# The last expert layer's up products in three fp32r passes over split weights, with turned shared products

## What was changed

The up weights of the routed experts are kept as two fp32r parts: `HIGH` (a rounded copy, made by ScalarE for experts 0 to 3 and by GpSimd for 4 to 7) and the rest, which VectorE writes over the loaded weights. A product is then three fp32r matmuls (`mm3`: high by high, high by low, low by high). `HIGH` lies over buffers that are used only earlier; other small buffers lie over each other and over `XN` and `STAGE`. The turned rows are split by ScalarE and VectorE. Down products stay fp32. The shared up weights are loaded and split on GpSimd during the attention before. The shared up products are turned: weights are stationary and 512 tokens move, so that the hidden rows come out turned and go to the down products without turns; two pairs of PSUM banks alternate. Weight loads of experts 1 to 4 wait for shared products, those of 5 to 7 stand behind the store of the shared result. Each expert now gets at least one tile. The diff, cut to its core (the removed buffer declarations stand again in the kernel above):

```diff
+                    else:
+                        @block.sync
+                        def _(sp):
+                            next_shared["load"](sp)
...
+                        if next_shared:
+                            next_shared["halve"](pool)
...
+        def shared_weights(ctx, PARTS):
+            RAW = sbuf(ctx, "RAW", [P, KD * 2 * HID3])
+            loaded, halves = sem(ctx, "shared_loaded"), sem(ctx, "shared_halves")
+            def load(sp):
+                sp.dma_start(RAW[:, :], A["f3_w"][E3][:, 0:KD * 2 * HID3]).then_inc(loaded, 16)
+                sp.wait_ge(loaded, 16)
+            def halve(pool):
+                pool.wait_ge(loaded, 16)
+                pool.tensor_copy(PARTS[0], RAW[:, :]).then_inc(halves, 1)
+                pool.wait_ge(halves, 1)
+                pool.tensor_tensor(PARTS[1], RAW[:, :], PARTS[0].bitcast(F32), ALU.subtract).then_inc(halves, 1)
+            return dict(load=load, halve=halve)
...
+        def routed(gate, WS, XN_AT, STAGE_AT):
...
-                W = sbuf(ctx, "W", [P, E + 1, WIDTH])
+                WU = sbuf(ctx, "WU", [P, E, UPW], F32R)
+                WDN = sbuf(ctx, "WDN", [P, E, WIDTH - UPW])
+                WD = sbuf(ctx, "WD", [P, WIDTH - UPW])
+                HIGH_AT = (nc.sbuf_base + 31) // 32 * 32
+                HIGH = sbuf(ctx, "HIGH", [P, E * UPW + T * 4], F32R)
+                def over(at, *buffers):
+                    made = []
+                    for name, shape, dt in buffers:
+                        made.append(nc.alloc_sbuf_tensor_at(phase[0] + name, shape, dt, offset=at))
+                        at += (math.prod(shape[1:]) * 4 + 31) // 32 * 32
+                    return made
+                PR, CMP, BYRANK, WEIGHTS, PAST, SLOTS, BASE, BEFORE, TRIF = over(
+                    HIGH_AT + 4 * UPW, ("PR", [P, 4, T, E], F32), ("CMP", [P, 2, T * E * E], F32), ("BYRANK", [P, 2, T, E], F32), ("WEIGHTS", [P, 2, T, E], F32),
+                    ("PAST", [P, NT, E], F32), ("SLOTS", [P, T, E], F32), ("BASE", [P, E, E], F32), ("BEFORE", [P, E * E], F32), ("TRIF", [P, P], F32))
+                *XT, HIDDEN, XE = over(HIGH_AT + 4 * 2 * UPW, ("XT_hi", [P, KD, B * S], F32R), ("XT_lo", [P, KD, B * S], F32R),
+                                       ("HIDDEN", [P, T, HALF], F32), ("XE", [P, 2, T, ROW], F32))
+                HG, HF, YB = over(XN_AT, ("HG", [P, HID3], F32), ("HF", [P, HID3], F32), ("YB", [P, 3, D], F32))
+                HT, XB, *XTB = over(STAGE_AT, ("HT", [P, 2, HID3], F32), ("XB", [P, NB, ROW], F32), ("XTB_hi", [P, 2, D], F32R), ("XTB_lo", [P, 2, D], F32R))
...
+                xt_hi, xt_lo = sem(ctx, "xt_hi"), sem(ctx, "xt_lo")
...
-                w_in, shared_in = sem(ctx, "w_in"), sem(ctx, "shared_in")
+                w_in, shared_in = [sem(ctx, f"w_in_{e}") for e in range(E)], sem(ctx, "shared_in")
+                w_high, w_high_late, w_low, x_hi = (sem(ctx, s) for s in ("w_high", "w_high_late", "w_low", "x_hi"))
...
+                FIRST = 4
+                PAIRS = ((GU[:, 0, :], GU[:, 1, :]), (HP[:, :], XP[:, :]))
...
-                        sp.dma_start(W[:, E, :], A["f3_w"][E]).then_inc(shared_in, 16)
-                        for e in range(E):
-                            sp.dma_start(W[:, e, :], A["f3_w"][e]).then_inc(w_in, 16)
+                        sp.dma_start(WD[:, :], A["f3_w"][E][:, UPW:WIDTH]).then_inc(shared_in, 16)
+                        def expert(e):
+                            sp.dma_start(WU[:, e, :].bitcast(F32), A["f3_w"][e][:, 0:UPW]).then_inc(w_in[e], 16)
+                            sp.dma_start(WDN[:, e, :], A["f3_w"][e][:, UPW:WIDTH]).then_inc(w_in[e], 16)
+                        for e in range(FIRST + 1):
+                            if e > 0:
+                                sp.wait_ge(up_done, 2 * e - 1)
+                            expert(e)
...
+                        sp.wait_ge(up_done, T)
...
+                                for e in range(FIRST + 1, E):
+                                    expert(e)
...
+                        for j in range(4):
+                            pool.wait_ge(xt_b if j % 2 else xt_a, j // 2 + 1)
+                            pool.wait_ge(xt_hi, j + 1)
+                            pool.tensor_tensor(XT[1][:, j % 2, half(j)], XTF[:, j % 2, half(j)], XT[0][:, j % 2, half(j)].bitcast(F32), ALU.subtract).then_inc(xt_lo, 1)
...
+                        def high(e):
+                            pool.wait_ge(w_in[e], 32)
+                            pool.tensor_copy(HIGH[:, e * UPW:(e + 1) * UPW], WU[:, e, :].bitcast(F32)).then_inc(w_high_late, 1)
+                        pool.wait_ge(down_done, T)
+                        high(FIRST)
+                        pool.wait_ge(scattered, 16 * 2 * T)
...
+                            if FIRST + 1 + i < E:
+                                high(FIRST + 1 + i)
...
-                        for j in (0, 2):
+                        for j in range(4):
...
-                            act.activation(XTF[:, 0, half(j)], NBANK[j], ACT.Copy).then_inc(xt_a, 1)
+                            if j % 2 == 0:
+                                act.activation(XTF[:, 0, half(j)], NBANK[j], ACT.Copy).then_inc(xt_a, 1)
+                            else:
+                                act.wait_ge(xt_b, j // 2 + 1)
+                            act.activation(XT[0][:, j % 2, half(j)], NBANK[j], ACT.Copy).then_inc(xt_hi, 1)
...
-                            act.activation(HG[:, :], GU[:, 0, :], ACT.Silu).then_inc(silu_done, 1)
+                            act.activation(HG[:, :], PAIRS[n % 2][0] if n < T else GU[:, 0, :], ACT.Silu).then_inc(silu_done, 1)
...
-                            act.wait_ge(h_turned, n + 1)
-                            if n >= 2:
+                            act.wait_ge(h_turned, n - T + 1)
+                            if n < T + 2:
+                                act.wait_ge(down_done, T)
+                            else:
...
-                        for n in range(ITEMS):
+                        def high(e):
+                            act.wait_ge(w_in[e], 32)
+                            act.activation(HIGH[:, e * UPW:(e + 1) * UPW], WU[:, e, :].bitcast(F32), ACT.Copy).then_inc(w_high, 1)
+                        def x_high(n):
+                            act.wait_ge(x_turned, n - T + 1)
+                            if n >= T + 2:
+                                act.wait_ge(up_done, n - 1)
+                            act.activation(XTB[0][:, n % 2, :], XP[:, 0:D], ACT.Copy).then_inc(x_hi, 1)
+                        act.wait_ge(xt_lo, 4)
+                        for s in range(T):
+                            silu(s)
+                            if s == 0:
+                                act.activation(XE[:, 1, :, 0:D], XE[:, 0, :, 0:D], ACT.Copy).then_inc(copied, 1)
+                            if s == 1:
+                                high(0)
+                        act.wait_ge(experts_ready, 1)
+                        for e in range(1, FIRST):
+                            high(e)
+                        x_high(T)
+                        for n in range(T, ITEMS):
...
+                            if n + 1 < ITEMS:
+                                x_high(n + 1)
...
-                            if n == 0:
-                                act.activation(XE[:, 1, :, 0:D], XE[:, 0, :, 0:D], ACT.Copy).then_inc(copied, 1)
...
-                            did(dve.tensor_scalar(TE[:, 2, :], TE[:, 1, :], MAGIC, None, ALU.subtract))
+                            did(dve.tensor_scalar(TE[:, 2, :], TE[:, 1, :], MAGIC, 1.0, ALU.subtract, ALU.max))
...
+                        def shared_full(s):
+                            dve.wait_ge(silu_done, s + 1)
+                            dve.tensor_tensor(HIDDEN[:, s, :], PAIRS[s % 2][1], HG[:, :], ALU.mult).then_inc(h_full, 1)
...
-                            if n > 0:
-                                dve.wait_ge(h_turned, n)
+                            if n > T:
+                                dve.wait_ge(h_turned, n - T)
...
-                        def x_copy(n):
-                            dve.wait_ge(x_turned, n - T + 1)
-                            if n >= T + 2:
-                                dve.wait_ge(up_done, n - 1)
-                            dve.tensor_copy(XTB[:, n % 2, :], XP[:, 0:D]).then_inc(x_out, 1)
+                        def low(e):
+                            if e < FIRST:
+                                dve.wait_ge(w_high, e + 1)
+                            else:
+                                dve.wait_ge(w_high_late, e - FIRST + 1)
+                            dve.tensor_tensor(WU[:, e, :], WU[:, e, :].bitcast(F32), HIGH[:, e * UPW:(e + 1) * UPW].bitcast(F32), ALU.subtract).then_inc(w_low, 1)
+                        def x_low(n):
+                            dve.wait_ge(x_hi, n - T + 1)
+                            dve.tensor_tensor(XTB[1][:, n % 2, :], XP[:, 0:D], XTB[0][:, n % 2, :].bitcast(F32), ALU.subtract).then_inc(x_out, 1)
...
```

(147 more changed lines are left out.)

## What the kernel has to compute

```python
E = 8
K = 2
H = 256
I = 512
...
shared_out = _silu_and_mul(x @ shared_gate_up) @ shared_down
router_logits = x @ gate_w
probs = jax.nn.softmax(router_logits, axis=-1)
topk_w, topk_i = lax.top_k(probs, K)
topk_w = topk_w / jnp.sum(topk_w, axis=-1, keepdims=True)
combine = jnp.sum(jax.nn.one_hot(topk_i, E, dtype=x.dtype) * topk_w[..., None], axis=1)

def body(acc, we):
    wg, wd, cw = we
    h = _silu_and_mul(x @ wg) @ wd
    return (acc + cw[:, None] * h, None)
```

## Where the time went without the edit

| What | us |
|---|---|
| Time, median of 3 runs (lowest, highest) | 988.2 (984.89, 990.96) |
| Profiled execution: its time, its span | 998.41, 996.6 |
| TensorE busy (matmul) in the span | 914.4 |
| Shared part, 796 to 851: TensorE busy, granted clock | 47.17 of 55, 0.90 |
| Routed part, 851 to 986: TensorE busy, granted clock | 135.00 of 135, 1.00 |
| Same stretch: VectorE, ScalarE, GpSimd busy | 35.37, 26.86, 32.71 |
| Load of one expert's weights (1,536 KB), issue to landing | 6.4 |

### Its profile

How to read it: one execution, slowest core, us unless ns; L and a number is a source line. 1 busy time by engine, 2 the same in 40 slices (tenths; PEclk the granted TensorE clock), 3 DMA queues, 4 the chain that set the end, 5 groups by cost and what they waited for, 6 DMA issues and landing times. The chain is left out here.

```text
span 996.6 us, 15037 instructions
## 1 busy us (share of the span) xinstructions
PE 914.4 (92%) x4939; PEld 687.3 (69%) x4954; DVE 566.6 (57%) x1061; ACT 345.6 (35%) x612; POOL 427.6 (43%) x337
## 2 busy tenths in 40 slices
PE   7999998988799999999959979898799797999997
PEld 4899996976566666667749957686478554566664
DVE  6788886659243434442478987677877441222221
ACT  3454543410133333433425436343154321112121
POOL 5787873030377887876422230630360015122223
PEclk9999999989899999998979999999999998999999
DMA  8321110049356436454520010100000394122211
GB/s 309 131 87 49 45 45 1 2 143 408 123 94 142 84 71 156 80 78 100 167 84 2 1 38 1 38 1 1 12 0 1 117 428 147 54 44 42 36 35 11
DMA packets 38595, 84.84 MB, mean 85 GB/s; under 512 B 9741, under 2 KB 27533, under 8 KB 36014
## 3 DMA queue, kind: packets, MB, share of 16 engines
q1 hardware_dynamic: 22062, 64.56, 18.4%
q0 software_dynamic: 16176, 19.31, 11.5%
q10 hardware_dynamic: 288, 0.07, 0.0%
HBM read 71.23 MB, written 20.68 MB: 92 GB/s over the span
## 5 line engine op out<-in xcount | busy, mean ns | idle before, releaser
L2569 PE MATMUL ffn_GU<-ffn_W,ffn_XTB 128*128 x252 | 91.4, 486 | 3.9 <-DVE ffn_XTB L2472 3.0
L1865 POOL DMA_INDIRECT out_x<-ffn_YB,ffn_XB x23 | 35.8, 1557 | 120.8 <-DVE ffn_YB L1993 118.4
L2044 PE MATMUL ffn_GU<-ffn_W,ffn_XTB 128*128 x184 | 85.0, 605 | 0.0
L2456 DVE TENSOR_TENSOR ffn_GB<-ffn_GU,ffn_BIAS 128x352 f32<-128x352 f32 x63 | 33.0, 524 | 90.7 <-PE ffn_GU L2569 72.6
L2274 POOL DMA_INDIRECT kept_MARKED<-scratch_rows,kept_IDX x63 | 62.2, 987 | 52.1 <-DMA scratch_rows<-ffn_WEIGHT 33.2
L2569 PEld LDWEIGHTS ffn_GU<-ffn_W,ffn_XTB 128*128 128x128 f32 x252 | 43.6, 191 | 37.1 <-issue 23.2
L2071 PE MATMUL ffn_DN<-ffn_W,ffn_HT 128*128 (+1 forms) x248 | 60.3, 387 | 7.1 <-ACT ffn_HT L1888 7.1
L2600 PE MATMUL ffn_DN<-ffn_W,ffn_HT 96*128 x252 | 64.8, 379 | 0.0
L1982 DVE COPY ffn_XTB<-ffn_XP 128x256 f32<-128x256 f32 x23 | 9.7, 424 | 86.3 <-PE ffn_XP L2053 86.3
L2044 PEld LDWEIGHTS ffn_GU<-ffn_W,ffn_XTB 128*128 128x128 f32 x184 | 33.1, 189 | 35.9 <-issue 33.4
L2071 PEld LDWEIGHTS ffn_DN<-ffn_W,ffn_HT 128*128 128x128 f32 x248 | 46.3, 195 | 16.2 <-ACT ffn_HT L1888 7.2
(11 more groups left out here) (528 smaller groups left out, 2487.7 us busy)
## 6 DMA issues: line engine op xcount, KB each, us to landing
ffn_W<-in_f_w SPq DMA_DIRECT2D x9, 1536.0 KB, 6.4
ffn_W<-in_f_w SPq DMA_DIRECT2D x16, 608.0 KB, 18.2
attn_W<-in_L_pairs SPq DMA_DIRECT2D x7, 1088.0 KB, 5.0
scratch_rows<-in_rows_empty SPq DMA_DIRECT2D x1, 2967.0 KB, 13.8
ffn_XB<-scratch_rows SPq DMA_DIRECT2D x23, 129.0 KB, 2.0
ffn_BIAS<-in_f_bias SPq DMA_DIRECT2D x1, 2816.0 KB, 15.4
kept_STAGE<-in_f_w SPq DMA_DIRECT2D x1, 2048.0 KB, 7.8
kept_NEXT<-in_L_pairs SPq DMA_DIRECT2D x2, 768.0 KB, 6.7
```

The costliest lines, as they stand in the source:

```text
L1865: pool.indirect_dma_start(out[:, :], bass.IndirectOffsetOnAxis(ap=XB[:, i % NB, D:D + 1].bitcast(I32), axis=0), YB[:, i % 3, :], None, bou ...
L2044: last = pe.matmul(GU[:, m, :], x, weights(e, k * 2 * HID3 + m * HID3, HID3), start=k == 0, stop=k == KD - 1)
L2456: dve.tensor_tensor(GB[:, n % 2, :], GU[:, n % 2, 0:2 * HID], BIAS[:, bass.ds(e * (2 * HID), 2 * HID)], ALU.add).then_inc(biased, 1)
L2569: last = pe.matmul(GU[:, n % 2, 0:2 * HID], XTB[:, i % 2, k * P:(k + 1) * P], flat[:, bass.ds(e * WIDTH0 + k * 2 * HID, 2 * HID)], start=k ...
```

## Expected

TensorE was taken to bound the last layer: 19.6 us from routed tiles plus 17.5 us from the shared part, less 4 us of waits, is 33 us off 988, so 955 us, 8 in 10 between 946 and 966.

## Measured

The kernel now needs 2.6% less time.

The changed kernel takes 962.9 us (median of 4; 961.0 to 966.1) where the kernel before, beside it, takes 989.5 us: ratio 0.974, 95% interval 0.970 to 0.979, some 27 us less. The forecast was 955 us, 946 to 966. Six more runs of the changed kernel later gave a median of 961.9 us, ratio 0.973 (0.970 to 0.976).

The account below looks back on a forecast made before the run.

Parts of the forecast that it names:

- The routed pitch: Last layer's routed tiles: four passes become three in four products, 0.85 us less, pitch 5.96 to 5.1 us, 19.6 us over 23 tiles.
- price of about 0.21 us: Cost of one TensorE pass, from a 512-column fp32 record holding two passes (592 ns) and an fp32r record holding one (389 ns).
- The shared part: Eight shared tiles ahead of the routed ones: the first routed up starts near 834 for 851.5, 17.5 us less.
- first routed product at 834 us: End of the shared part: TensorE through near 833, first scattered rows back by 833, so first routed up near 834.
- The waits and the lower clock: In the eight shared tiles before the change: some 10 us of their some 55 us are waits and a lower granted clock.
- The sum of 33 us: Whole gain: 19.6 us routed plus 17.5 us shared minus 4 us of waits, giving 955 us.
- Waits for the late experts: Experts 5 to 7, loaded behind the store and copied by GpSimd before its additions: 4 us of waits in VectorE and TensorE.
- fewer passes: Shared up products at the head: 96 passes taking 20.5 us, 27.3 before.
- the turns that went: Shared tiles: the turns of the hidden rows go, 8 x 0.48 = 3.8 us.
- The scatter: Shared part: takes 20 us, can start about 8 us earlier, near 810, with the first rows back by 833.
- The strongest way to the other side: Splitting weights holds eight experts' first tiles 5 us each (40 us), scatter keeps its end: 995 us; chance of slower 0.02.

## Looking back

### Why the prediction was right, and where its sum was not

The time of 962.9 us lies inside 946 to 966 us and the direction was forecast at 0.96. It lies near the upper end, though: 27 us were gained and 33 forecast. The main cause of the gain is TensorE's work in the 23 routed tiles, three passes for four in each up product: the routed part went from 145.3 us to 126.7 and 127.5 us in two profiles. The rest came from the head of the layer, all that runs ahead of the first routed product: 59.4 us before, 49.9 and 48.1 us after. Of these 9.5 to 11.3 us, 9.5 are the change; the other 1.8 us are the clock, which in the shorter one stood at half for 3.4 us and in the other two for 6.8 us.

- **The routed pitch: near in sum, by two errors that partly cancel.** The forecast was 0.85 us a tile (19.6 us in all), one pass of 0.21 us less in each of four products. Measured: 0.77 us a tile, 17.8 to 18.6 us with the end. An fp32r pass of 512 columns is not a quarter of an fp32 product. Passes start 0.233 us apart, a product takes 0.70 us for 0.86, and the step from fp32 to three passes alone is 0.62 us a tile: with the routed products alone put back into fp32 the pitch was 5.82 us for 5.20 and the routed part took 141.4 us for 126.7; with a fourth fp32r pass it took 148.1 us. The forecast's price of about 0.21 us rests on the difference of two record durations, 592 and 389 ns; starts of neighbouring fp32r matmuls in the same profile, in an earlier attention, already stood 0.23 us apart. The other 0.15 us a tile was not forecast. It is the move of the register read off the path: put into the kernel before alone, it took the pitch from 5.97 to 5.82 us and the routed part from 145.3 to 141.5 us. That it filled part of the gap was luck. The Trainium skill ("FP8 and Floating Point Precision", TensorE Precision Notes) says that true FP32 takes four passes through the array. The trace agrees: an fp32 product is 0.86 us, four times 0.215. The Trainium skill ("TensorE: Matmul & The Clock Gate", Wait — 56ns, not 53.3ns?) gives 215.7 ns from start to start for 512 columns at the full clock; the quarter of an fp32 product here agrees, but the fp32r passes measured 233 ns, and for them the measurement decides.
- **The shared part: mis-sized, 17.5 us forecast and 9.5 to 11.3 measured.** The forecast for the changed kernel was near: first routed product at 834 us, which is 47.7 us behind the layer's start in the profile it was made from. Measured were 49.9 and 48.1 us; that the start stood at 832.5 us is no better hit, since the layer began 3.7 us earlier in that profile. The step that failed is the base, the 851.5 us it was subtracted from. That profiled execution held a stall that the kernel does not usually have: VectorE and ScalarE idle for 7.1 and 10.7 us behind work that had ended, TensorE dry for 6.35 us and then at half clock. A second profile of the same kernel had the head of the layer at 59.4 us for 65.2, and the routed tiles equal to 0.2 us. The waits and the lower clock, "some 10 us" in the forecast's words, were in large part this stall. What stopped the two engines stays open.
- **A difference from one execution, subtracted from the median of others.** The profiled execution took 998.4 us, outside the 984.9 to 991.0 of the other times. The sum of 33 us was taken off 988. Against the profile it came from, the layer became 33.7 us shorter; that this is so near is luck too, since the layer had the stall in it, and the forecast took off 4 us of waits that never came. One question was missing: is the profiled time within the range of the times? If not, find the excess before using the stretch that holds it.
- **Waits for the late experts: 4 us forecast, 0 and 0.3 us measured.** The pitch of 5.20 us holds from the second routed tile on, and TensorE waits for nothing from there to the last tile. In a second profile one tile began 0.3 us late, behind a subtraction of VectorE that took 4.09 us for 2.28. The weights of experts 5 to 7 came in time.
- **The cost at the seam was not in the sum.** With the routed weights not split, the head took 46.8 us for 48.1 at the same clock: 1.3 us for the high and low parts of the first experts.
- **The head's own terms.** With the turned products in fp32 the head took 53.2 us (964.4 us in all), so fewer passes are worth 5.1 us there at the same clock, for some 7 in the forecast. The other 4.4 us of the head's 9.5 (an estimate from these windows) are not split by a run: the turns that went (3.8 us in the forecast), the wait of 1.6 to 1.9 us for the shared weights, and that of 1.2 us for the first scattered rows, against a new wait of 1.2 us before the first routed product. The scatter started 10.4 us earlier after the layer's start (21.6 for 32.0 us), for 8 forecast, and nothing waited for it. With the shared weights loaded and split inside the layer the head took 56.2 us (968.2 us in all): doing it early spares 6 to 8 us that the split would have cost, and is no gain against a kernel that splits nothing.

The strongest way to the other side, splitting that holds each expert's first tile for 5 us, did not happen: no tile from the second on began more than 0.3 us late. VectorE was busy for 48.6 us of the 126.7 and GpSimd for 44.7.

### What to carry to other kernels

Read a matmul's rate from the starts of neighbouring records of the same kind, never from a difference of durations of two kinds: three fp32r passes bought 18% of an fp32 product here (0.86 to 0.70 us), and four lost 9%. Before subtracting anything from a profile, hold its own time against the other times, and if it lies outside, look for one long idle stretch with a releaser that had long ended. Compare two stretches only where the granted clock was the same: one more spell of 3.4 us at half clock is 1.8 us here. A register read in front of dynamically addressed matmuls cost 0.15 us a tile in a loop that looked full; read it one tile early, behind work that is queued.

### What the runs showed of the hardware

- A pass of 512 fp32r columns with its own weight load: 0.233 us from start to start at the full clock, 0.43 us at half; an fp32 product of 512 columns: 0.86 us, two records 0.43 us apart. Matmuls of 512 bf16 columns, also with a weight load each, start 0.216 us apart (12 in 2.75 us, the last lasting 0.38). So a weight load with every pass is not by itself the reason for 0.233 us; what is, no run shows.

```profile
779.13 2.47 PEld L155 LDWEIGHTS attn_TR<-WARM 128*128 128x128 bf16 x12
779.34 2.75 PE L155 MATMUL attn_TR<-WARM 128*128 128x512 bf16 x12
```

- A register read right before the matmuls that use it: 0.15 us a tile, 3.2 us from the first of 23 tiles to the last, though the page shows no idle time for it. Some 0.10 us of it is in the first record of the group, 0.69 us long for 0.59.
- The granted clock fell to half about 7 to 8 us after the layer's start in every profile but that with the late shared load, where it fell after 3 us. The spell took 6.8 us in three profiles of the kernel before and its variant; in code that is the same up to there, it took 6.8 us in one profile of the changed kernel and 3.4 us in the next.
- Kernels with the code of the changed one ahead of this layer reach it between 780.6 and 785.8 us of the span, and the kernel before at 783.2 and 786.3 us; so differences of a few microseconds are to be read inside the layer and not from the end of the span.
- GpSimd took 4.50 us for a subtraction of 2048 elements and 1.89 us for the copy. VectorE took 2.28 us for the same subtraction, and 3.0 to 4.1 us where a copy of GpSimd ran beside it, which then took up to 2.5 us.
